# The queries' latent over 128 rows instead of 64

**Profiler page.** The page is one execution under the profiler, slowest core; times in us unless marked ns, Lnnn a source line. Parts: engine busy times, 40 slices in busy tenths (PEclk is TensorE's granted clock), DMA queues, the critical chain, the costliest instruction groups (busy, mean ns, idle before and its releaser), DMA issues.

```text
span 489.3 us, 6977 instructions
## 1 busy us (share of the span) xinstructions
PE 429.0 (88%) x2248; PEld 248.6 (51%) x2248; DVE 366.1 (75%) x1071; ACT 236.8 (48%) x339; POOL 144.0 (29%) x209
## 2 busy tenths in 40 slices
PE   1978799900898999999999999999999987979997
PEld 0532224400554545545555555555554555858986
DVE  5689998531794888888888878888797977767353
ACT  1423323211004677676776666766677654363321
POOL 0247777634001212121222212122231411160052
PEclk9989855555555999999999999999999998997999
DMA  8618999768992556975578665786611013700531
GB/s 220 162 48 261 310 329 321 250 199 193 229 181 50 120 150 144 204 150 156 146 170 203 135 161 142 184 199 135 199 44 46 23 43 100 173 1 0 126 92 44
DMA packets 39556, 73.94 MB, mean 151 GB/s; under 512 B 7952, under 2 KB 14864, under 8 KB 39520
## 3 DMA queue, kind: packets, MB, share of 16 engines
q1 hardware_dynamic: 37664, 72.79, 57.3%
q10 hardware_dynamic: 1856, 0.71, 0.6%
HBM read 42.67 MB, written 30.47 MB: 150 GB/s over the span
## 4 chain that ended last, share of the span: by engine, by line
PE 56%; DVE 11%; DMA 6%; issue 1%; ACT 1%; SPq 1%; ACTq 0%; DVEq 0%
PE bank L822 16%; PE bank L862 14%; PE st_ps L841 13%; DMA q_st<-nmax 2%; DMA attended<-av 2%; DMA k_st<-k_parts 2%; DVE masked_sb L733 2%; PE bank L1239 2%; PE st_ps L1249 2%; PE st_ps L1215 1%; PE st_ps L1213 1%; DVE mx_part L737 1%; PE bank L1195 1%; SPq L579 1%; DVE xn L787 1%
## 5 line engine op out<-in xcount | busy, mean ns | idle before, releaser
L671 ACT ACTIVATE probs<-st_ps 128x1024 f32<-128x1024 f32 x192 | 152.1, 828 | 102.5 <-PE st_ps L841 99.2
L822 PE MATMUL bank<-k_st,q_st 120*128 120x512 f32 (+3 forms) x384 | 137.8, 413 | 26.5 <-DMA k_st<-k_parts 25.3
L733 DVE CUSTOM_DVE_ANT_0 masked_sb<-bank,causal_sb 128x256 f32<-128x256 f32 (+3 forms) x256 | 118.0, 485 | 37.8 <-PE bank L822 37.3
L822 PEld LDWEIGHTS bank<-k_st,q_st 120*128 120x128 f32 x384 | 74.1, 202 | 109.0 <-DVE mx_part L733 46.3
L841 PE MATMUL st_ps<-q_st,k_st 122*128 122x512 f32 (+3 forms) x384 | 108.5, 367 | 3.6 <-ACT probs L671 2.4
L641 POOL TENSOR_SCALAR_AFFINE_SELECT probs<-probs 128x256 f32<-128x256 f32 (+1 forms) x128 | 54.9, 449 | 154.2 <-ACT probs L671 154.1
L737 DVE TENSOR_REDUCE mx_part<-bank 128x1 f32<-128x512 f32 x128 | 87.5, 684 | 11.7 <-PE bank L822 11.6
L862 PE MATMUL bank<-probs,v_st 128*16 128x512 f32 (+3 forms) x768 | 86.6, 500 | 0.5 <-ACT av L677 0.5
L841 PEld LDWEIGHTS st_ps<-q_st,k_st 122*128 122x128 f32 x384 | 63.5, 194 | 16.5 <-ACT probs L671 9.8
L275 ACT ACTIVATE rhi<-rot 128x1024 fp32r<-128x1024 f32 x16 | 16.9, 1057 | 53.2 <-POOL rot L246 53.2
L244 POOL TENSOR_TENSOR rot<-prod 128x512 f32<-128x512 f32 x16 | 28.5, 1779 | 32.7 <-DVE prod L350 32.6
(11 more groups left out here) (166 smaller groups left out, 428.7 us busy)
## 6 DMA issues: line engine op xcount, KB each, us to landing
q_st<-q_parts SPq DMA_DIRECT2D x16, 640.0 KB
k_st<-k_parts SPq DMA_DIRECT2D x16, 640.0 KB
attended<-av SPq DMA_DIRECT2D x32, 256.0 KB, 5.9
k_parts<-rhi SPq DMA_DIRECT2D x16, 256.0 KB, 3.3
k_parts<-rlo SPq DMA_DIRECT2D x16, 256.0 KB, 3.3
q_parts<-rhi SPq DMA_DIRECT2D x16, 256.0 KB, 3.2
q_parts<-rlo SPq DMA_DIRECT2D x16, 256.0 KB, 3.2
q_st<-q_parts SPq DMA_DIRECT2D x16, 256.0 KB
```

The source lines that it names most:

```text
L671: nc.scalar.activation(probs[:, m % NPT, :, 0:w], st_ps[m % 2][:, :, 0:w], ACT.Exp, scale=SCALE).then_inc(s_ex, 1)
L733: nc.vector.tensor_tensor_reduce(out=masked[:, m % SRING, 0:n], in0=ps[:, 0:n], in1=causal_sb[:, TB - n:TB], scale=1.0, scalar=NEG, op0=AL ...
L822: nc.tensor.matmul(s_ps[e % SRING][:, 0:n], q_st[0:SR, k % RING, h, t * P:(t + 1) * P], k_st[0:SR, k % RING, h, c * TB:c * TB + n], start= ...
```

**Starting point.**

| what | before |
|---|---|
| median of the timed runs | 490.02 us |
| the profiled execution's own time | 491.0 us |
| its span | 489.3 us |
| mean granted TensorE clock | 0.883 |
| TensorE busy | 429.0 us (88%) |
| VectorE busy | 366.1 us (75%) |
| ScalarE busy | 236.8 us (48%) |
| GpSimd busy | 144.0 us (29%) |

**Reference program.**

```python
kv_c = x @ W_kv                       # rank 32, then RMS-normed
q_c = x @ W_q                         # rank 64: the queries' latent
q_content = heads(q_c @ W_qdec, 8)    # 16 heads
k_content, v = heads(kv_c @ W_kdec, 8), heads(kv_c @ W_vdec, 8)
k_rope = heads(x @ W_krope, 32)
q_rope = heads(q_c @ W_qrope, 32)
q_rope, k_rope = _apply_rope(q_rope, cos, sin), _apply_rope(k_rope, cos, sin)
scores = q @ k.T * scale              # content and rope joined, causal softmax, @ v, @ W_o
```

**Patch.** The latent is computed twice (the weight `W_q` stands twice side by side, so that the product has 128 columns), and `qcT` has 128 rows, the second 64 a copy of the first. The weights that contract with it, `w_qrp` and `w_qd`, get 64 further rows that are zero, set by GpSimd at the start.

```diff
-            w_kv, w_q, w_kr = sb1("w_kv", [P, KVR]), sb1("w_q", [P, QR]), sb1("w_kr", [P, H * RD])
-            w_qr, w_qd = sb1("w_qr", [QR, H * RD]), sb1("w_qd", [QR, H * HD])
+            w_kv, w_q, w_kr = sb1("w_kv", [P, KVR]), sb1("w_q", [P, 2, QR]), sb1("w_kr", [P, H * RD])
+            w_qr, w_qd = sb1("w_qr", [QR, H * RD]), sb1("w_qd", [P, H * HD])
...
-            w_krp, w_qrp = sb1("w_krp", [P, 2, 2, P]), sb1("w_qrp", [QR, 2, 2, P])
+            w_krp, w_qrp = sb1("w_krp", [P, 2, 2, P]), sb1("w_qrp", [P, 2, 2, P])
...
-            qcT, kvT = sb1("qcT", [QR, N]), sb1("kvT", [KVR, N])
+            qcT, kvT = sb1("qcT", [P, N]), sb1("kvT", [KVR, N])
...
-                                 (w_qd[:, :], a["W_qdec"]), (w_kd[:, :], a["W_kdec"]), (w_vd[:, :], a["W_vdec"]),
+                                 (w_qd[0:QR, :], a["W_qdec"]), (w_kd[:, :], a["W_kdec"]), (w_vd[:, :], a["W_vdec"]),
...
-                pool.wait_ge(s_wa, 16 * 4)
+
+                pool.memset(w_qrp[QR:P, :, :, :].rearrange("c h x q -> c (h x q)"), 0.0).then_inc(s_wp, 1)
+                pool.memset(w_qd[QR:P, :], 0.0).then_inc(s_wp, 1)
+                pool.wait_ge(s_wp, 2)
+                pool.wait_ge(s_wa, 16 * 5)
...
-                            pool.tensor_copy(dst[:, half, x, :].rearrange("c (r h) -> c r h", r=RH), v).then_inc(s_wp, 1)
+                            pool.tensor_copy(dst[0:src.shape[0], half, x, :].rearrange("c (r h) -> c r h", r=RH), v).then_inc(s_wp, 1)
...
-                for dst, src in ((ident[:, :], a["ident"]), (w_q[:, :], a["W_q"]), (w_kv[:, :], a["W_kv"]),
+                for dst, src in ((ident[:, :], a["ident"]), (w_q[:, 0, :], a["W_q"]), (w_q[:, 1, :], a["W_q"]), (w_kv[:, :], a["W_kv"]),
...
-                    nc.scalar.activation(qcT[:, tb * TB:(tb + 1) * TB], bank[4 + tb][0:QR, :], ACT.Copy).then_inc(s_qcT, 1)
+                    nc.scalar.activation(qcT[:, tb * TB:(tb + 1) * TB], bank[4 + tb][:, :], ACT.Copy).then_inc(s_qcT, 1)
...
-                pe.wait_ge(s_wa, 16 * 4)
+                pe.wait_ge(s_wa, 16 * 5)
...
-                    nc.tensor.matmul(bank[4 + tb][0:QR, :], w_q[:, :], xnT[:, tb * TB:(tb + 1) * TB],
+                    nc.tensor.matmul(bank[4 + tb][:, :], w_q[:, :, :].rearrange("p c q -> p (c q)"), xnT[:, tb * TB:(tb + 1) * TB],
...
-                pe.wait_ge(s_wp, 8)
+                pe.wait_ge(s_wp, 10)
```

**Outcome.** Faster: a run takes 1.0% less time than it did.

The kernel with the change takes 485.64 us (median of 13 runs, 483.10 to 488.56), the kernel before in the same comparison 490.12 us (13 runs, 488.50 to 496.71). The ratio is 0.990 with a 95% interval of 0.987 to 0.993: about 1% faster. The profiled execution after has a span of 483.4 us against 489.3 us, and a mean granted clock of 0.908 against 0.883.

A forecast was written before the change was run, and what follows sets the result against it. VectorE and the stores bound the first stage while TensorE keeps up; 5.85 us of waits less some 1.1 us returning gives about 4.8 us, so 490.0 - 4.8 = 485.2 us; predicted 485.3 us, range 483.0 to 490.1.

The forecast's parts named there:

- the last four rotary steps: End of the first stage: these steps fall back to VectorE's own pace, so about 4.8 us leave the stage's end.
- VectorE and the stores set the pace until 85 us: First stage: TensorE's half clock costs little until 85 us, as VectorE is busy 4.00 of 4.00 us.
- 5.85 us of waits: Last rotary steps: VectorE's waits for TensorE before three groups of products, 1.67, 2.09 and 2.09 us, are removed.
- the returned part: Last rotary steps: some 1.1 us come back as waits for ScalarE and shared access of VectorE and GpSimd.
- That the clock stays full: Queries' products in the first stage: filling 128 rows keeps TensorE's clock full (2.4 GHz), as for the keys.
- That attention gains nothing: Attention: no gain, clock low either way after TensorE idles over 20 us; VectorE busy 9.75 of 10 us in its opening.
- That the added work is beside the path: Second small weight load, two GpSimd memsets and the copy over 128 partitions lie off the path.
- The rival: First stage: unchanged 32-row content and value products pull the clock down, giving 490.2 us; within 0.2% had chance 0.18.

**Why the prediction was right.**

**The main cause.** In the kernel before, TensorE ran the last rotary steps of the first stage at half its clock (1.2 GHz). It had 3.8 us of rotary products and 2.07 us of values' products for each step, and VectorE waited 1.67, 2.09 and 2.09 us for it before three groups of products. With the change the clock comes back to full before that, the waits are gone, the last step's products start at 93.36 us instead of 97.90 us, and the kernel takes 485.64 us instead of 490.12 us. With the values' products moved to earlier steps, at the half clock and over the old 64 rows, the last step's products started at 93.99 us and the ratio was 0.989, that of the change 0.990. From the products of the 13th of the 16 steps to those of the last it took 16.68 us before, 11.87 us with the change and 11.87 us with the values moved: TensorE's load in those steps was the cost.

**Where the gain lies.** The prediction put it in the last four rotary steps alone and said that VectorE and the stores set the pace until 85 us. That held: VectorE's products of the thirteenth step start at 81.49 us after the change and at 81.22 us before, though the clock in between was full for part of the time.

**How large it is.** The prediction took 5.85 us of waits, less 1.1 us that return as waits for ScalarE and shared access, and came to 4.8 us. Measured in the trace, the last step came 4.54 us earlier. VectorE now waits 1.08 us for ScalarE before two of the low parts, so the returned part was rightly seen, but only one of the two lies before the last step's products. From the 13th step to the last the change saved 4.81 us; the 0.27 us by which these steps began later in this execution make 4.54 us of it. The time of 485.64 us lies 0.3 us from the 485.3 us that was forecast. That closeness is in part luck: the interval of the ratio alone spans about 3 us, and the forecast rested on a clock that did not behave as it said.

**That the clock stays full.** This step was wrong. The prediction expected the clock to hold through the queries' steps as it does through the keys'. It does not hold through the keys' either. In the kernel before it was at half from 24 to 26 us, within the first keys' products over 128 rows, and full again by 28 us, although TensorE did not pause while it fell (windows as start:end, length, busy us of PE, PEld, DVE, ACT, POOL, clock, DMA share, GB/s):

```profile
24.00:26.00 2.00, 2.00 (x3) 0.66 (x2) 1.65 (x4) 0.21 (x1) 0.00 (x0) 0.50 0.00 0
...
28.00:30.00 2.00, 1.36 (x10) 0.78 (x8) 2.00 (x5) 0.00 (x0) 0.07 (x1) 1.00 0.00 0
```

With the change it fell in the queries' steps all the same, near 61 us instead of 58 us, stood at half until about 75 us, and fell again at 85 us. The gain came because it returned in time. That it fell 3 us later is no effect to build on: with the added rows set to zero it fell at 56 us. With the rotary products alone over 128 rows it returned as well (0.93 in the window from 75 to 80 us, 486.18 us); with only the content products over 128 rows, and TensorE just as busy, it stayed at 0.50 and nothing was gained (490.54 us). The mean granted clock says the same over more runs: 0.900 to 0.915 in 21 runs of kernels with the rotary products over 128 rows, 0.875 to 0.891 in 27 runs of kernels with them over 64.

What pulls the clock down stays open. Whether it is the 32-row products that remain was not tried. Another possible cause are pauses: TensorE had paused ahead of the fall at 58 us in the kernel before (busy 2.73 of 4 us from 54 to 58 us) and ahead of the one at 85 us with the change (busy 3.25 of 5 us from 80 to 85 us). But the kernel before kept the full clock from 30 to 40 us with TensorE busy 6.63 of 10 us, and lost it near 24 us without a pause. The second fall cost nothing only because TensorE had by then caught up and waited 1.75 us for VectorE.

The Trainium skill, in "TensorE: Matmul & The Clock Gate", section "What's actually happening", says that the clock is held back by default and that recent activity of the engine releases it. The return near 75 us, after TensorE had been busy without a pause from 66 us, agrees. The kernel before does not agree: it was busy without a pause from 62 to 96 us over 64 and 32 rows and stayed at 0.50, and the measurement decides.

**That attention gains nothing.** Held. After TensorE's idle stretch between the stages (25.8 us before the first score product) the clock was at 0.50 in both, and in the window from 130 to 140 us VectorE was busy 9.67 of 10 us, against 9.75 before.

**That the added work is beside the path.** Held. The two memsets took 0.52 and 0.20 us on a GpSimd that then waited 13.6 us for a load. TensorE's first product started at 11.71 us instead of 10.87 us, released by VectorE and not by the added load; with the start-up work as it was before it started at 10.87 us in one profile and at 11.67 us in another, so the difference is spread. With all of the added work in place and only the queries' rotary products back over 64 rows, the ratio was 0.999 (0.995 to 1.003).

**The rival.** The prediction's strongest way to no gain was that the 32-row products pull the clock down all the same. The clock did fall, but the conclusion did not follow, since it came back in every profile with the rotary products over 128 rows.

**What to carry to other kernels.**

Where TensorE's granted clock stays low though the engine shows as busy throughout, look at how many rows its products span: spanning all 128, even with zeros, cost nothing in time per product here (3.78 us a step at the half clock over 64 rows and over 128) and let the clock come back. What that is worth is read from the waits of the engine that sets the pace, in the steps where TensorE ends last, and not from the share of time at the half clock: before the change the clock was at half from 58 us to the end of the stage, and up to about 85 us that cost next to nothing. And before changing the clock, see whether the load can be moved: the values' products between earlier steps took off the same wait with three edited lines.

**What the runs showed of the hardware.**

- A TensorE stream without a pause stayed at the half clock for 34 us when its products spanned 64 and 32 rows. When the rotary products among them spanned 128 it came back to the full clock, after about 9 us without a pause in two profiles and after about 14 us in the third; it made no difference whether the added rows held a copy of the data or zeros on both sides.
- In the keys' steps the clock fell to 0.50 at 24 us in the kernel before though TensorE had been busy 4.00 of 4 us from 18 to 22 us and 2.00 of 2 us from 22 to 24 us.
- In the second layer the clock dipped or not from one profile to the next. The stretch from the router's product to the key-value sums took 20.2, 17.0, 18.6, 18.5, 17.0 and 20.2 us in the six profiles, with code that is the same in all six. That is 3.2 us, two thirds of what the change is worth, and a reason to compare medians of runs and not two spans.
